# Matmuls without a reader ahead of the first filter, and the channel filter made during the spatial filter's passes

## The edit

Four things change. TensorE no longer waits for `consts` (the centred spatial weights, made by VectorE) at its start, only ahead of the spatial filter. Five fp32 matmuls of the identity with 448 columns of constants are put in between the small steps of the front, and 20 bf16 matmuls of 448 columns between the spatial filter and the transposes, behind a wait for the root; they write a bank that nobody reads. The second matmul of the channel filter comes ahead of the spatial filter on TensorE. And on VectorE the channel filter's work comes ahead of the spatial filter's.

```diff
+RUN_IN = 20
...
             front_mid(0)
             tap_constants()
+            front_centre(0)
+            front_channel_filter(0)
             front_sum_squares(0)
             front_parts(0)
-            front_centre(0)
-            front_channel_filter(0)
             for g in range(0, GROUPS - 1):
...
             pe.wait_ge(w_loaded, 3 * 16)
-            pe.wait_ge(consts, 2)
             pe.wait_ge(setup, 1)
             pe.wait_ge(cleared, 4)
...
+            def run_in(n):
+
+                for _ in range(n):
+                    mm(PS[:, 6, 0:CH], identf, cs[:, 0:CH], start=True, stop=True)
+
+            run_in(2)
             pair_mean(0, 0, front)
+            run_in(1)
             front_mid(0)
+            run_in(1)
+            front_channel_filter(0)
+            run_in(1)
+            pe.wait_ge(consts, 2)
             for i in range(NSP):
                 pixel = spatial_filter(0, i)
             pixel.then_inc(sfT_ready, 1)
-            front_channel_filter(0)
             pe.wait_ge(ternary, 2)
+            pe.wait_ge(sfsd_ready, 1)
+            for _ in range(RUN_IN):
+                mm(PS[:, 6, 0:CH], identb[0:3 * PITCH, :], selb[:, :, :].rearrange("p t c -> p (t c)")[:, 0:CH],
+                   start=True, stop=True)
             for j in range(NJ):
                 front_transpose(0, j)
```

## The computation

```python
x = x + L0(_gn(x))      # dynamic filter, below
x = x + L1(_gn(x))      # gated 1x1 convolution
x = x + L2(_gn(x))      # ternary 3x3 convolution
x = x + L3(_gn(x))      # attention over 56*56 pixels

# L0, on the normalised x (B=8, C=64, K=3):
pooled = x.mean((2, 3))
y = relu(pooled @ w1.T + b1)
y = (y @ w2.T + b2).reshape(B, C, 9)
y = (y - y.mean(-1)) / (y.std(-1, ddof=1) + 1e-10)
cf = y * fn_std                                  # channel filter
sf = einsum('bchw,nc->bnhw', x, ws) + bs         # spatial filter, 9 taps
sf = (sf - sf.mean(1)) / (sf.std(1, ddof=1) + 1e-10) * (GAIN / K)
out = sum over taps t of shifted(x, t) * cf[:, :, t] * sf[:, t]
```

## Where the time went without the edit

| what | value |
| --- | --- |
| time, median of 3 runs (lowest to highest) | 1657.02 us (1655.85 to 1657.96) |
| the profiled execution's own time / its span | 1657.63 us / 1655.8 us |
| PE busy over the span | 1591.5 us (96%) |
| DVE, ACT, POOL busy | 1214.3 (73%), 1181.3 (71%), 1112.7 us (67%) |
| PE busy from 20 to 25 us, 25 to 30, 30 to 35, 35 to 40 | 5.00, 2.97, 0.00, 3.70 us |
| the load of the weights: issue | 2.12 us |
| group 0, mean over the chunks ready (DVE, end of L512) | 11.38 us |
| group 0, last spatial-filter pass ends | 27.46 us |
| group 0, root of the spatial filter (ACT L905) | 29.62 to 29.87 us |
| group 0, parts ready (DVE L602 ends) | 34.96 us |
| group 0, VectorE's work on the channel filter (L554 to L570) | 34.88 to 38.17 us |
| group 0, first tap's matmul | 40.09 us |

### One profiled run, no edit

One profiled execution on the slowest core, in us unless ns is written; L12 is line 12 of the kernel. 1 busy time (PEld: TensorE's weight loads), 2 busy tenths in 40 slices (PEclk: granted clock), 3 DMA queues, 4 the chain that ended last, 5 costly groups with the idle time before them and its releaser, 6 DMA issues.

```text
span 1655.8 us, 29770 instructions
## 1 busy us (share of the span) xinstructions
PE 1591.5 (96%) x10979; PEld 824.5 (50%) x10979; DVE 1214.3 (73%) x2338; ACT 1181.3 (71%) x2280; POOL 1112.7 (67%) x910
## 2 busy tenths in 40 slices
PE   4999999999998999999999999999999999999996
PEld 3457457466464344444444444444444444444442
DVE  5866866857847777777777777777777777777750
ACT  2054053053045689999999999999999999999984
POOL 1720720720812378888888888888888888888887
PEclk9999999999999799999999999999999999999999
DMA  2010211201135105000000600000410000000000
GB/s 85 1 40 40 69 40 47 72 29 54 55 43 145 58 7 111 12 13 13 12 13 14 114 12 13 13 12 13 70 58 13 13 12 13 12 8 7 7 7 12
DMA packets 15586, 57.21 MB, mean 35 GB/s; under 512 B 4560, under 2 KB 11088, under 8 KB 13008
## 3 DMA queue, kind: packets, MB, share of 16 engines
q1 hardware_dynamic: 15440, 55.31, 12.5%
HBM read 30.94 MB, written 24.22 MB: 33 GB/s over the span
## 4 chain that ended last, share of the span: by engine, by line
PE 83%; DVE 9%; POOL 3%; issue 2%; ACT 2%; DMA 0%; POOLq 0%; DVEq 0%; ACTq 0%
PE PS L1434 29%; PE PS L1368 15%; PE PS L1407 14%; PE PS L1301 7%; PE PS L1256 5%; PE PS L1246 3%; POOL accP L1162 2%; DVE nmt L759 2%; DVE st L507 2%; PE PS L1356 1%; DVE nmt L766 1%; PE PS L1344 1%; PE PS L1291 1%; PE PS L1290 1%; PE PS L1212 1%
## 5 line engine op out<-in xcount | busy, mean ns | idle before, releaser
L759 DVE TENSOR_REDUCE nmt<-PS 128x1 f32<-128x448 f32 x1323 | 767.0, 617 | 222.4 <-PE PS L1368 221.8
L1162 POOL TENSOR_TENSOR accP<-accP,Pb 128x512 f32<-128x512 f32 x504 | 639.6, 1269 | 87.8 <-ACT Pb L1025 36.9
L1025 ACT ACTIVATE Pb<-PS 128x896 f32<-128x896 f32 (+1 forms) x700 | 626.8, 901 | 83.0 <-PE PS L1407 76.0
L990 ACT ACTIVATE PS<-PS,nmt 128x448 f32<-128x448 f32 x588 | 357.7, 608 | 25.8 <-DVE nmt L759 10.4
L1434 PE MATMUL PS<-Pb,VT 128*64 128x448 f32 x1400 | 323.6, 541 | 1.7 <-ACT Pb L1025 1.2
L1434 PE MATMUL PS<-Pb,xnf 128*64 128x448 f32 x1400 | 322.6, 539 | 0.0
L1368 PE MATMUL PS<-xnp,xin 96*64 96x448 bf16 x1408 | 250.5, 369 | 9.8 <-ACT PS L990 5.3
L1407 PE MATMUL PS<-xin,xnp 99*64 99x448 bf16 x1372 | 244.8, 353 | 0.7 <-ACT Pb L1025 0.6
L1368 PE MATMUL PS<-Ka,Qa 96*64 96x448 bf16 x1372 | 243.3, 353 | 0.9
L1407 PE MATMUL PS<-Qa,Ka 99*64 99x448 bf16 x1372 | 240.4, 353 | 0.0
L1368 PEld LDWEIGHTS PS<-xnp,xin 96*64 96x64 bf16 x1408 | 81.5, 113 | 147.0 <-issue 68.9
(11 more groups left out here) (169 smaller groups left out, 1877.7 us busy)
## 6 DMA issues: line engine op xcount, KB each, us to landing
saved_v<-VT SPq DMA_DIRECT2D x4, 1600.0 KB, 11.3
xin<-in_x SPq DMA_DIRECT2D x4, 1568.0 KB, 6.6
saved_x<-xw SPq DMA_DIRECT2D x4, 1568.0 KB, 5.1
out<-xw SPq DMA_DIRECT2D x28, 224.0 KB, 1.9
saved_parts<-parts SPq DMA_DIRECT2D x4, 1176.0 KB, 8.0
xw<-saved_x SPq DMA_DIRECT2D x21, 224.0 KB, 2.6
xnf<-saved_v SPq DMA_DIRECT2D x2, 1600.0 KB, 17.3
VT<-saved_v SPq DMA_DIRECT2D x2, 1600.0 KB, 16.2
```

Of the source, the lines that this page charges most:

```text
L759: nc.vector.reduce_max(nmt[:, target % 2, b, t:t + 1], PS[0:BLK, bank, 0:CH], X, negate=True).then_inc(mx_free, 1)
L990: return nc.scalar.activation(PS[0:BLK, bank, 0:CH], PS[0:BLK, bank, 0:CH], ACT.Exp, bias=nmt[:, target % 2, b, t:t + 1], accum_out=sm[:, ...
L1025: nc.scalar.activation(Pb[:, j % PSLOTS, 0:m, :], PS[:, 2 * (k % 2):2 * (k % 2) + m, 0:CH], ACT.Exp).then_inc(exp_done, 1)
L1162: nc.gpsimd.tensor_tensor((accQ if j < TO_ACCP else accP)[:, :, REST:CH], (accQ if j <= TO_ACCP else accP)[:, :, REST:CH], Pb[:, j % PSLOT ...
```

## Forecast, written ahead of the run

The first 47 us, a chain without slack on a slow TensorE clock, was to set the gain: minus 6.8 us at best, minus 2.5 if the clock falls halfway, weighed about evenly to 1652.3 us, range 1648.8 to 1657.0.

## On the chip

About level: a run takes 0.28% less time than it did.

The changed kernel takes 1651.8 us (median of 14 executions, 1649.99 to 1657.54) against 1657.2 us before (14 executions, 1655.68 to 1657.96). The ratio is 0.9972, with a 95% interval of 0.9964 to 0.9981: faster by 0.28%, about 5 us. The forecast was 1652.3 us, with a range of 1648.8 to 1657.0.

What follows compares the result with a forecast made beforehand.

Steps and rivals of the forecast that it cites:

- The front is a chain without slack, so what is saved there reaches the end: First 47 us, statistics to first taps: savings or losses there reach the end, because the whole attention stage follows.
- The spatial filter runs at the low clock before: Spatial filter in the kernel before: its 56 passes in 11.03 us probably run at 1.2 GHz, not 2.4.
- The weights land at 10.8 us, so two fp32 matmuls delay the statistics by 2.05 us: Start of the front: two fp32 matmuls hold pair_mean from 11.86 to about 13.9 us; what follows comes 2.05 us later.
- An fp32 matmul of 448 columns takes 0.75 us at the high clock and 1.5 at the low one: Price of each added fp32 matmul in the front, two passes: 0.75 us fast, 1.5 us slow.
- The spatial filter starts about 2.5 us late: After the three single fp32 matmuls: spatial filter starts at about 18.9 us if the clock has risen by then.
- Spatial filter in 5.7 us at best, or the clock falls halfway and the gain at its end is 0.8 us: Spatial filter's 56 passes: 5.7 us at the high clock, gaining 2.8 us; if it falls halfway, 0.8 us gained.
- The 20 matmuls fit into VectorE's 5 us if they start fast, and overrun by 2.3 us if slow: Between spatial filter and transposes: 3.8 us, inside VectorE's 5.05 us; 2.3 us overrun if the clock falls halfway.
- Transposes save 1 us, first taps 2.5 to 3.4 us: After the 20 matmuls: transposes save about 0.25 us per four passes, first taps 2.5 to 3.4 of 6.85 us.
- The channel filter's move brings nothing by itself: Channel filter in the front: hidden behind the transposes, off the path, so it brings nothing itself.
- The way to end slower: Front: clock stays low, filter 3.8 us late, 20 matmuls overrun 2.4, under 4.4 us returned: about 1659 us; slower 0.07.
- the case in which the clock holds through the filter: Spatial filter: all 56 passes at the high clock, ending at 24.6 us; weighed about evenly with the clock falling halfway.
- the best case's 6.8: Whole front: high clock through spatial filter, transposes and first taps sums to minus 6.8 us.

## Review

### Why the prediction was right, and which steps were not

The kernel took 1651.8 us, 5.4 us less than before, where 1652.3 was forecast. The main cause is TensorE's clock in the front of the kernel (what comes before the first add of taps, at 46.93 us before), raised from 1.2 to 2.4 GHz in two places: ahead of the spatial filter by the five fp32 matmuls without a reader, and ahead of the transposes and first taps by the 20 bf16 ones. In an execution of 1650.53 us the spatial filter took 6.72 us in place of 11.03, and the first 18 tap passes 3.58 in place of 6.85. Each place was tried alone: with only the 20 the kernel took 1654.2 us (2.9 less than before), with only the five 1654.97 (2.1 less by the medians, but a ratio of 0.9995 that is not clear of 1), and the 5.4 us of both are about the sum. With neither, and only the new order of work, it took 1656.7 us against 1657.08, the same.

- **The front is a chain without slack, so what is saved there reaches the end.** Right within about 1 us. In that execution the first add of taps came 6.40 us sooner, and its time was 6.3 us below the kernel before beside it. In all seven profiles the way from the first add of taps to a fixed point in the last group's work (the first matmul of L1356 there, at 504 to 510 us) took 463.3 us. The rest took 1144.7 to 1146.4 us (1145.5 before), and a second stretch of low clock lies in it, which begins at 520 to 531 us and ends at 547 to 557. It was longest, 31 us in place of 24 to 27, in the two profiles with the longest rest: with the order alone (1146.3 us; the front was 1.20 us shorter and the span only 0.4) and with the five fp32 matmuls alone (1146.4). That it is the cause was not tried by itself.
- **The spatial filter runs at the low clock before.** Right, and the granted clock now shows it: 22 passes in 2 us where it is 1.00 (2.4 GHz), 13 where it is 0.50 (1.2 GHz), and 12 or 13 in the kernel before. In the kernel before the column reads 1.00 in the slow front too; there the durations have to tell.
- **The weights land at 10.8 us, so two fp32 matmuls delay the statistics by 2.05 us.** Wrong. It took the landing time of the wrong transfer: of the two into the same tile, the 576 KB one holds the taps of the later convolution, and TensorE waits for the one of 253 KB, issued at 2.12 us, which lands 6.9 us later in the profile before:

```profile
wz<-in_weights SPq DMA_DIRECT2D x1, 253.0 KB, 6.9
```

The first of the five started at 9.0 to 9.3 us in the four profiles that have them, the averaging over channel pairs moved from 11.86 to 12.66 us, and ScalarE's chunks moved by 0.46 us (15.61 to 16.07), even where the clock stayed low.
- **An fp32 matmul of 448 columns takes 0.75 us at the high clock and 1.5 at the low one.** Mis-sized. That price is of matmuls that follow each other; the single ones took 0.95 and 1.7 to 1.8 us.
- **The spatial filter starts about 2.5 us late.** Mis-sized, as it carries the 2.05 us: +0.76 us in the execution of 1650.53 us, where the clock rose at 14.6 us, and +2.85 where it did not rise in time.
- **Spatial filter in 5.7 us at best, or the clock falls halfway and the gain at its end is 0.8 us.** The fall is right and was seen in both profiles in which the clock had risen, at about 18.7 and 21.5 us, while the filter ran. The size was too small: the filter ended 2.4 and 3.5 us sooner than before. In one of the two the start, at 16.48 us and not 18.9, accounts for it; in the other the filter started at 17.19 us, and by an estimate from its rows some 48 of the 56 passes were through before the clock fell. The 0.8 does not come out of the forecast's own terms either: from 18.9 us on, 28 passes fast and 28 slow take 8.4 us and end 0.2 us sooner than 27.46.
- **The 20 matmuls fit into VectorE's 5 us if they start fast, and overrun by 2.3 us if slow.** The second is what happens: the clock had fallen in the filter, they took 6.47 us, and the transposes were held by 1.36 us (1.89 in an execution where the clock had not risen before, 1.18 with the 20 alone), less than the 2.3.
- **Transposes save 1 us, first taps 2.5 to 3.4 us.** Right: 1.04 and 3.27 us, wherever the 20 bf16 matmuls had raised the clock.
- **The channel filter's move brings nothing by itself.** Right in the time: with the order alone the ratio was 0.9999 (0.9991 to 1.0008).
- **The way to end slower: the clock stays low through the spatial filter, about 1659 us.** This path exists. In 25 executions of the changed kernel five took 1657.1 to 1657.5 us, and the two of them that were profiled have a spatial filter of 10.68 us. The first add of taps comes 0.07 and 0.17 us later there, not 2 us; in the latter the delay ahead of the filter is 2.85 us and not 3.8, and the overrun 1.89 and not 2.4. Without the 20 matmuls three of 12 executions took 1659.7 to 1660.1 us.

That the total, 1652.3 us, is so near the measured 1651.8 is in part luck, because errors cancel: the cost of the matmuls ahead of the filter was taken too high, and the case in which the clock holds through the filter was given half of the weight, although it fell in both profiles in which it had risen. The 6.40 us of the execution of 1650.53 us are near the best case's 6.8 by other terms than those it was added up from. And one execution in five had no gain, a share that the forecast did not have.

Whether the clock rises in time varied between executions of the changed kernel: just before 15 us in one, and in two not until the 20 bf16 matmuls, which began at 32.3 and 32.6 us. With the five fp32 matmuls alone, and the same front up to there, it rose at about 12 us. The Trainium skill, "TensorE: Matmul & The Clock Gate", Part 1 (The HAM clock gate), says that the activity window which decides on the clock "doesn't reset when your kernel starts". By the same section of the Trainium skill the point of the rise therefore varies by 500 ns either way. The rises here do vary, but by far more than that, and the measurement decides. That this phase separates the five executions from the other 20 is likely by these profiles, but was not tried by itself.

### What to carry to other kernels

Where TensorE's first matmuls lie on the only chain, time them against the same shapes later in the kernel; a factor of two is the clock, and matmuls without a reader in the waits ahead of them can win it back, as 5 of 1657 us here. Count what such matmuls delay as well as what they speed up: the 20 bf16 ones won 4.3 us and cost 1.2 to 1.9. Judge such a change by many executions, not by one profile, since one in five here had no gain at all.

### What had not been expected of the hardware

- A clock that had risen fell during the spatial filter although TensorE was busy all the time: in the two profiles that show it, the stretches before and after the fall are 100% busy, at 1.00 and at 0.50. These were passes of 18 columns, each with a weight load of 116 columns. In the kernel before the same passes, busy without a gap for 11.03 us, did not raise the clock: the first taps behind them were still at 0.38 us each. What it is about them was not tried.
- fp32 weight loads follow the clock too. In the 56 passes they fill nearly all of the time (10.76 us of loads in 10.87 us of work in the profile after), and the passes ran at 22 and at 12 in 2 us.
- Transposes gain from the high clock: four take 0.42 us where it is up and 0.63 where not. The Trainium skill, "TensorE: Matmul & The Clock Gate", Part 4 (PE-mode transpose), says that the full clock does not engage for them. Once other matmuls had raised it, these traces show otherwise, and the measurement decides.
- The clock falls once more at the start of the attention: between 540 and 550 us the column reads 0.50 before and after the change. Its place and its length differ between the profiles (24 to 31 us), and the time from 510 us on, to the end, differs by up to 1.7 us.
